# Three mask tiles of a head moved between VectorE and GpSimd, and layer 0's leaky scores and exponentials run two tiles ahead

## The chip, the core and the metric

The kernel runs on one core of one Trainium2 chip. The metric is the device time of one execution in microseconds. All times below are microseconds. PE is TensorE, ACT is ScalarE, DVE is VectorE, POOL is GpSimd, SP is the engine that issues the DMAs.

## What is computed

Eight graphs of 1024 nodes with 256 features go through four attention layers, each masked by the graph's 0/1 adjacency matrix:

```
layer 0: p = fc(x); logits = q(p) + k(p)^T; leaky(masked logits); softmax; out = att @ p + x
layer 1: softmax(masked q k^T / 16) @ x @ Wc, residual, layer norm
layer 2: 8 heads of width 32: softmax(q k^T / sqrt(32) + log(clip(adj))) @ v, Wo, residual, norm
layer 3: norm, 8 heads of width 32, weights * (0.25 + 0.75 adj) renormalised, Wo, residual,
         norm, gelu(h @ Wf1 + bf1) @ Wf2, residual
```

In layers 2 and 3 the kernel uses that the adjacency factor can be multiplied on behind the exponential: probabilities are exp(score) times a mask, and a column of ones beside the values gives their sums.

## The kernel before

The loop is over graphs. Each engine has its program written out by hand in order, and semaphores tie the engines together; an engine works strictly through its own list. A matrix of 1024 x 1024 scores is handled in eight key tiles t of 128 rows, each in two halves c of 512 columns.

**A head** (layers 2 and 3, function `head` of each engine; there are 8 per layer, so 16 per graph and 128 in all). While head h is computed, the row maxima of head h + 2 are prepared. PE's list for a tile t is: at t = 2 one small transpose of the maxima of head h + 1 (`rows_of_maxima`, L686); four products for the maximum of head h + 2 (L675); four score products of head h, two for each half c (L654); and the four products with the values for the tile three behind (`with_values`, L706). Heads 6 and 7 have no maxima to prepare.

ACT takes the exponential of each half of the scores (L916 or L920). Then the mask is multiplied on, either by DVE (L1181, two halves, from the score bank in PSUM into `region_p`) or by POOL (L1453, the whole tile, in `region_p`). `POOL_TILES` says which tiles POOL takes; DVE takes the others. DVE also makes the maxima of head h + 2. On even tiles that is a reduction over 1024 columns (L1195). On odd tiles ("lead tiles") PE computes the difference of the two halves, ACT takes its relu (L929), and DVE adds and reduces 512 columns (L1191). For that difference POOL subtracts keys once a head (`key_difference`, L1446; in heads 0 to 3 of each layer, for head h + 4, it stands between two mask tiles).

The scores of a head rotate through three PSUM banks (`SCORE_BANKS`), and the transpose at t = 2 takes a turn in them too. A half whose mask DVE multiplies on keeps its bank until DVE is through; a half of a POOL tile gives it back when ACT's exponential is done. Counting the ring, the second half of tile t + 1 needs the bank of the first half of tile t; the first half of tile t + 2 needs that of the second half of tile t; behind the transpose (tile 1 to 2) both halves of tile 2 need those of tile 1. At t = 3 ACT also copies the sums of the previous head out of PSUM (`take_sums`, L943), ahead of the relu, and PE's first value product of the head waits for that copy.

**Layer 0** (function `layer0` of ACT and DVE, `attend` of PE). For each tile: POOL prepares a penalty from the adjacency (L1484); DVE adds the key row and takes the maximum (`masked_top`, L1225 to L1231); ACT makes the scaled copy (`slack_of`, L948); DVE takes the leaky score (`leaky`, L1237); ACT takes the exponential (`exp_of`, L953); PE transposes the tile (L614); ACT copies the transpose (`copy_probs`, L895); PE multiplies with the values (L625); DVE scales and adds into `y` (L1254). PE's list is: transpose tile 0, transpose tile 1, values of tile 0, transpose tile 2, values of tile 1, and so on. The transpose of tile t waits for exponential t and for the copy of tile t - 1. The first tiles are begun at the end of the graph before (`layer0_start` on ACT, `start` on DVE), while PE multiplies the last feed-forward products (`ff2`, L565), whose results DVE adds to `y` (L1409).

Of the kernel before, what the change touches and what calls it, by code (L numbers as in the profile page):

```python
# [28 lines left out]
T = N // P  # L29
C = D // P  # L30
HALF = 512
H = 8
# [3 lines left out]
AUG = 3 * DK + 1  # L36
LAG = 3
RING = 4
POOL_TILES = {h: (0, 2, 3, 5, 7) for h in range(H - 2)}
POOL_TILES[H - 2] = (1, 3, 5, 7)  # L40
POOL_TILES[H - 1] = (1, 3, 4, 6)
DVE_TILES = {h: tuple(t for t in range(T) if t not in POOL_TILES[h]) for h in range(H)}
POOL_MASKS = sum(len(POOL_TILES[h]) for h in range(H))
DVE_MASKS = sum(len(DVE_TILES[h]) for h in range(H))


def masks_before(tiles, h, t):

    return sum(len(tiles[g]) for g in range(h)) + tiles[h].index(t)
# [92 lines left out]
def build(nc, a, out):  # L142
    B = out.shape[0]
    with ExitStack() as ctx:
# [190 lines left out]
        def att(b, layer, h, per, c):  # L335


            pair, k = h
            return (b * (2 * H) + pair * 2) * per + (layer * H + k) * per + c
# [20 lines left out]
        def wait_masked(eng, b, layer, h, t, c=1):  # L360
# [3 lines left out]
            else:  # L364
                eng.wait_ge(masked_pool, (b * 2 + layer) * POOL_MASKS + masks_before(POOL_TILES, h, t) + 1)

        def times(b, per):

            return b[0] * per + b[1] * per if isinstance(b, tuple) else b * per
# [13 lines left out]
        def wait_all_emptied(eng, b, name, n):  # L383

            na, nd = emptied_before(name, n - 1)
            last_a = UNITS[PLACE[(name, n - 1)]][2] == "A"
            eng.wait_ge(act_emptied, times(b, N_ACT) + na + last_a)
            eng.wait_ge(dve_emptied, times(b, N_DVE) + nd + (not last_a))
# [481 lines left out]
        def _(act):  # L870
# [18 lines left out]
            def copy_probs(b, layer, t):  # L889

                base = b * 2 * T + layer * T
                act.wait_ge(t_done, base + t + 1)
                act.wait_ge(av_done, base + (t - 1 if t >= 2 else 0))
                n = 1 if layer else 2
                nc.scalar.copy(probs_t[:, t % 2, 0:4 * n, :].rearrange("p t q -> p (t q)"),  # L895
                               flat[:, 4 * HALF:(4 + n) * HALF]).then_inc(t_act, 1)
# [49 lines left out]
            def slack_of(b, t):  # L946
                act.wait_ge(s_ready, times(b, 2 * T) + t + 1)
                nc.scalar.activation(slack[:, t % 2, :], scores[:, t % 3, :], ACT.Identity,  # L948
                                     bias=slack_q[:, t:t + 1], scale=0.01).then_inc(slack_done, 1)

            def exp_of(b, t):
                act.wait_ge(leaky_done, times(b, T) + t + 1)
                nc.scalar.activation(scores[:, t % 3, :], scores[:, t % 3, :], ACT.Exp,  # L953
                                     bias=neg_top[:, t:t + 1], accum_out=denom[:, t:t + 1]).then_inc(p_ready, 1)

            def layer0_start(b):

                for t in range(2):
                    slack_of(b, t)
                exp_of(b, 0)  # L960
                slack_of(b, 2)

            def layer0(b):

                for t in range(T):
                    copy_probs(b, 0, t)
                    if t + 1 < T:
                        exp_of(b, t + 1)
                    if t + 3 < T:
                        slack_of(b, t + 3)  # L970

# [14 lines left out]
            def whole(b, final):  # L986

                layer0(b)

                for half in range(2):  # L990
# [69 lines left out]
                if not final:  # L1060
                    layer0_start((b, 1))
# [14 lines left out]
        def _(dve):  # L1076
# [5 lines left out]
            def then(ins):  # L1082

                steps[0] += 1
                ins.then_inc(dve_step, 1)
                dve.wait_ge(dve_step, body[0] * DVE_STEPS + steps[0])
# [134 lines left out]
            def masked_top(b, t):  # L1221
                s = scores[:, t % 3, :]
                dve.wait_ge(pen_ready, times(b, T) + t + 1)
                dve.sem_inc(passed, 1)
                then(nc.vector.tensor_tensor_reduce(s, s, key_row[:, :], 1.0, LOWEST, ALU.add, ALU.max,  # L1225
                                                    top[:, t:t + 1]))
                then(nc.vector.tensor_scalar(top2[:, t:t + 1], top[:, t:t + 1], q_n[:, t:t + 1], None, ALU.add))

                then(nc.vector.scalar_tensor_tensor(top[:, t:t + 1], top2[:, t:t + 1], 0.01, top2[:, t:t + 1],
                                                    ALU.mult, ALU.max))  # L1230
                nc.vector.tensor_scalar(neg_top[:, t:t + 1], top[:, t:t + 1], -1.0, None, ALU.mult)\  # L1231
                  .then_inc(s_ready, 1)

            def leaky(b, t):
                s = scores[:, t % 3, :]
                dve.wait_ge(slack_done, times(b, T) + t + 1)
                nc.vector.scalar_tensor_tensor(s, s, q_n[:, t:t + 1], slack[:, t % 2, :], ALU.add, ALU.max)\  # L1237
                  .then_inc(leaky_done, 1)

            def layer0(b):  # L1240

                for t in range(T + 1):
                    if t + 1 < T:
                        leaky(b, t + 1)
                    if t + 3 < T:
                        masked_top(b, t + 3)
                    if t > 0:
                        u = t - 1
                        then(nc.vector.reciprocal(rden[:, u:u + 1], denom[:, u:u + 1]))
                        dve.wait_ge(av_done, b * 2 * T + u + 1)  # L1250
                        if u == 0:
                            dve.wait_ge(stored, b * 64)
                            dve.wait_ge(x_biased, b + 1)
                        nc.vector.scalar_tensor_tensor(y[:, u, :], ps[:, 6 + u % 2, 0:D], rden[:, u:u + 1],  # L1254
                                                       x_in[:, u, :], ALU.mult, ALU.add).then_inc(av_taken, 1)

            def start(b, before):

                wait_all_emptied(dve, before, "proj0", T)
                then(nc.vector.tensor_scalar(slack_q[:, :], q_n[:, :], 0.01, None, ALU.mult))  # L1260
                masked_top(b, 0)
                masked_top(b, 1)
                leaky(b, 0)
                masked_top(b, 2)

            def whole(b, final):
# [165 lines left out]
        def _(pool):  # L1432
# [16 lines left out]
            def head(b, layer, h):  # L1449
                for t in POOL_TILES[h]:  # L1450
                    pool.wait_ge(exp_done, att(b, layer, (0, h), 2 * T, 2 * t + 2))
                    p = probs[:, t % RING, :]
                    nc.gpsimd.tensor_tensor(p, p, mask[:, t, :], ALU.mult).then_inc(masked_pool, 1)  # L1453
                    if t == 3 and h < H - 4:
                        key_difference(b, layer, h + 4)

            pool.wait_ge(const_made, CONSTS)
# [119 lines left out]
```

## Time and profile before

| what | value |
|---|---|
| three runs | 4502.41, 4509.72 (median), 4519.51 |
| profiled execution | 4518.37, of which the span of the trace is 4516.6 |
| PE busy | 4107.8 (91%) |
| DVE, ACT, POOL busy | 2837.6 (63%), 2397.0 (53%), 2040.1 (45%) |
| fourth graph, layer 0 (1726.70 to 1763.80) | 37.10, PE busy 33.27, granted clock 0.95 |
| fourth graph, heads of layer 2 (1891.50 to 2008.50) | 117.00, PE busy 113.34, granted clock 0.95 |
| fourth graph, heads of layer 3 (2088.80 to 2204.80) | 116.00, PE busy 114.02, granted clock 0.97 |

Busy time is the union of an engine's instructions; matmuls overlap in their pipeline, so a PE that is shown busy may still be waiting between two of them, and the distance between the starts of like products says more. A granted clock of 1.00 is 2.4 GHz, 0.50 is 1.2 GHz.

### The profile page before, as it was taken

The page shows a single profiled execution, that of the slowest core. Times are in us where ns is not written, and L with a number is a line of the kernel's source. Part 1 is how long each engine was busy: PE and PEld are TensorE (multiplying, and loading weights), DVE is VectorE, ACT ScalarE, POOL GpSimd, SP SyncE. Part 2 cuts the span into 40 slices and gives each one's busy share as a digit, 9 for nine tenths or more (in the row PEclk, how much of TensorE's full clock was granted, in tenths as well). Part 3 has the DMA queues.
Part 4 walks back from the last instruction along what each step waited for, and adds up shares of the span by engine and source line. Part 5 has one row for each costly group of instructions (what it writes and reads, how often), then busy time and mean ns, then how long its engine had stood idle before and what let it go on. Part 6 is the DMA issues. An engine that isn't in the chain of part 4 may idle for free.

```text
span 4516.6 us, 71751 instructions
## 1 busy us (share of the span) xinstructions
PE 4107.8 (91%) x21040; PEld 2196.5 (49%) x21040; DVE 2837.6 (63%) x5536; ACT 2397.0 (53%) x4278; POOL 2040.1 (45%) x1160
## 2 busy tenths in 40 slices
PE   7998999989999899998999989998999989999898
PEld 5534365344754347543475434744347443474334
DVE  3676636766368664686646865468655676556764
ACT  3375633765337653476534765347653566435673
POOL 1184702756027560375503755036640466404663
PEclk9998999999999899998999989999999999999999
DMA  3201102011020110201102011110111101111010
GB/s 105 76 18 31 52 18 68 18 34 50 25 62 18 34 50 29 59 15 36 48 29 59 15 36 47 34 55 15 37 49 36 52 13 39 50 38 48 13 41 15
DMA packets 106304, 176.69 MB, mean 39 GB/s; under 512 B 27296, under 2 KB 50336, under 8 KB 105888
## 3 DMA queue, kind: packets, MB, share of 16 engines
q1 hardware_dynamic: 105888, 171.69, 13.2%
q8 instruction: 195, 3.19, 0.3%
q14 instruction: 221, 1.81, 0.1%
HBM read 83.12 MB, written 8.39 MB: 20 GB/s over the span
## 4 chain that ended last, share of the span: by engine, by line
PE 63%; issue 13%; POOL 10%; DVE 7%; ACT 4%; SPq 1%; DMA 1%; DVEq 0%; POOLq 0%; ACTq 0%
PE ps L706 13%; PE ps L573 9%; PE ps L565 9%; PE ps L625 8%; PE ps L675 8%; PE ps L654 8%; POOL region_p L1453 6%; PE ps L792 4%; PE ps L614 2%; DVE region_p L1181 2%; ACT lead L929 2%; POOL rstd L1465 1%; SPq L475 1%; POOL y_t L1516 1%; DMA region_k<-region_p 1%
## 5 line engine op out<-in xcount | busy, mean ns | idle before, releaser
L1453 POOL TENSOR_TENSOR region_p<-region_p,mask 128x1024 f32<-128x1024 f32 x608 | 1450.9, 2397 | 414.4 <-ACT region_p L920 411.2
L706 PE MATMUL ps<-region_p,shelf 128*64 128x512 f32 x3584 | 951.6, 601 | 5.1 <-ACT o_raw L943 5.1
L920 ACT ACTIVATE region_p<-ps 128x512 f32<-128x512 f32 x1216 | 664.6, 598 | 203.3 <-PE ps L654 203.1
L654 PE MATMUL ps<-region_q,region_k 97*64 97x512 bf16 x4096 | 714.3, 401 | 17.2 <-DVE region_p L1181 16.7
L1191 DVE CUSTOM_DVE_ANT_0 lead<-lead,ps 128x512 bf16<-128x512 bf16 x640 | 429.2, 684 | 394.7 <-ACT lead L929 374.0
L1181 DVE TENSOR_TENSOR region_p<-ps,mask 128x512 f32<-128x512 f32 x832 | 530.3, 680 | 67.9 <-ACT ps L916 67.4
L1195 DVE TENSOR_REDUCE row_max_bf<-ps 128x1 bf16<-128x1024 f32 x384 | 470.2, 1224 | 159.7 <-PE ps L675 159.7
L1465 POOL TENSOR_TENSOR rstd<-var_eps,minus_half 128x2 f32<-128x2 f32 (+1 forms) x160 | 116.7, 729 | 972.9 <-DVE var_eps L1127 972.9
L916 ACT ACTIVATE ps<-ps 128x512 f32<-128x512 f32 x832 | 446.4, 579 | 168.2 <-PE ps L654 161.4
L675 PE MATMUL ps<-region_k,region_q 96*64 96x512 bf16 x2816 | 506.7, 401 | 6.8 <-DVE row_max_bf L1191 6.8
L654 PEld LDWEIGHTS ps<-region_q,region_k 97*64 97x64 bf16 x4096 | 255.6, 112 | 457.8 <-DVE region_p L1181 197.1
L929 ACT ACTIVATE lead<-ps 128x512 bf16<-128x512 f32 x640 | 374.3, 599 | 98.9 <-PE ps L675 89.3
L1446 POOL TENSOR_TENSOR mask_exp<-region_k 96x512 bf16<-96x512 bf16 x128 | 149.8, 1170 | 425.7 <-DMA region_k<-region_p 425.7
L706 PEld LDWEIGHTS ps<-region_p,shelf 128*64 128x64 f32 x3584 | 267.4, 138 | 142.8 <-issue 38.7
L675 PE MATMUL ps<-mask_exp,region_q 96*64 96x512 bf16 x1280 | 262.1, 405 | 62.2 <-DVE row_max_bf L1191 38.8
L675 PEld LDWEIGHTS ps<-region_k,region_q 96*64 96x64 bf16 x2816 | 157.4, 114 | 322.2 <-issue 279.0
L1484 POOL TENSOR_SCALAR region_p<-mask 128x1024 f32<-128x1024 f32 x64 | 79.8, 1246 | 494.1 <-PE ps L614 474.6
L1000 ACT ACTIVATE region_p<-region_p,neg_top 128x1024 f32<-128x1024 f32 x64 | 73.5, 1149 | 350.7 <-DVE neg_top L1301 350.7
L573 PE MATMUL ps<-y_t,w_q 128*128 128x512 f32 x384 | 198.8, 661 | 66.9 <-ACT y_t L877 21.3
L573 PE MATMUL ps<-y_t,wf 128*128 128x512 f32 x512 | 240.7, 631 | 20.3 <-ACT y_t L877 13.4
L625 PE MATMUL ps<-values,region_k 128*128 128x256 f32 x1024 | 237.8, 388 | 0.0
L792 PE MATMUL ps<-y_t,region_q 128*128 128x512 f32 x512 | 229.7, 594 | 6.4 <-DVE shelf L1279 6.4
(160 smaller groups left out, 5779.7 us busy)
## 6 DMA issues: line engine op xcount, KB each, us to landing
mask<-in_adj SPq DMA_DIRECT2D x64, 512.0 KB, 6.7
mask<-in_adj_t SPq DMA_DIRECT2D x64, 512.0 KB, 3.5
y_t<-o_raw SPq DMA_DIRECT2D x224, 64.0 KB, 2.0
sums_t<-o_raw SPq DMA_DIRECT2D x224, 64.0 KB, 2.0
region_q<-region_p SPq DMA_DIRECT2D x192, 64.0 KB, 2.0
region_k<-region_p SPq DMA_DIRECT2D x192, 64.0 KB, 2.0
region_q<-sums_t SPq DMA_DIRECT2D x192, 64.0 KB, 2.0
region_k<-sums_t SPq DMA_DIRECT2D x192, 64.0 KB, 2.0
```

Source lines behind the costliest of these rows:

```text
L573: last = nc.tensor.matmul(ps[:, bank, :], weight[:, c, m * P:(m + 1) * P], y_t[:, c, half * HALF:(half + 1) * HALF], start=(c == 0), stop= ...
L625: last = nc.tensor.matmul(ps[:, 6 + (t - 1) % 2, 0:D], probs_t[:, (t - 1) % 2, k, :], (values0, values)[layer][:, k, :], start=(k == 0), s ...
L654: last = nc.tensor.matmul(ps[64 * m:64 * m + 64, BANKS["scores", h, t, c], :], k_aug[0:AUG, h, t * P + 64 * m:t * P + 64 * m + 64], q_aug[ ...
L675: last = nc.tensor.matmul(ps[64 * m:64 * m + 64, 2 * (t % 2) + c, :], q_aug[0:AUG - 1, n, t * P + 64 * m:t * P + 64 * m + 64], keys, start ...
L706: last = nc.tensor.matmul(ps[64 * c:64 * c + 64, VALUE_BANK, :], values_and_one, probs[:, t % RING, c * HALF:(c + 1) * HALF], start=(t == ...
L916: nc.scalar.activation(scores_t, scores_t, ACT.Exp, scale=DK ** -0.5).then_inc(exp_done, 1)
L920: nc.scalar.activation(probs[:, t % RING, c * HALF:(c + 1) * HALF], scores_t, ACT.Exp, scale=DK ** -0.5).then_inc(exp_done, 1)
L929: nc.scalar.activation(lead[:, t % 2, :], ps[:, 2 * (t % 2), :], ACT.Relu).then_inc(lead_ready, 1)
L1181: nc.vector.tensor_tensor(probs[:, t % RING, cut], ps[:, BANKS["scores", h, t, c], :], mask[:, t, cut], ALU.mult).then_inc(masked_dve, 1)
L1191: nc.vector.tensor_tensor_reduce(lead[:, t % 2, :], lead[:, t % 2, :], ps[:, 2 * (t % 2) + 1, :], 1.0, LOWEST, ALU.add, ALU.max, row_max_b ...
L1195: nc.vector.tensor_reduce(row_max_bf[i][:, t:t + 1], flat[:, (t % 2) * N:(t % 2 + 1) * N], AX.X, ALU.max)\
L1453: nc.gpsimd.tensor_tensor(p, p, mask[:, t, :], ALU.mult).then_inc(masked_pool, 1)
```

## The change

In heads 0 to 5 POOL takes tiles 0, 1, 2, 4, 6 where it took 0, 2, 3, 5, 7, so DVE masks 3, 5, 7 (the fourth, sixth and eighth) where it masked 1, 4, 6. Heads 6 and 7 keep their lists. The key difference stands behind POOL's second mask tile (tile 1) where it stood behind its third (tile 3). In layer 0 DVE's leaky score and ACT's exponential are issued one tile earlier in the order, and those of tile 1 move to the end of the graph before.

The constant, and POOL's list of a head:

```diff
-POOL_TILES = {h: (0, 2, 3, 5, 7) for h in range(H - 2)}
+POOL_TILES = {h: (0, 1, 2, 4, 6) for h in range(H - 2)}
...
                     nc.gpsimd.tensor_tensor(p, p, mask[:, t, :], ALU.mult).then_inc(masked_pool, 1)
-                    if t == 3 and h < H - 4:
+                    if t == POOL_TILES[h][1] and h < H - 4:
                         key_difference(b, layer, h + 4)
```

ACT, the end of a graph and layer 0:

```diff
                 for t in range(2):
                     slack_of(b, t)
-                exp_of(b, 0)
+                for t in range(2):
+                    exp_of(b, t)
                 slack_of(b, 2)
...
                 for t in range(T):
                     copy_probs(b, 0, t)
-                    if t + 1 < T:
-                        exp_of(b, t + 1)
+                    if t + 2 < T:
+                        exp_of(b, t + 2)
                     if t + 3 < T:
                         slack_of(b, t + 3)
```

DVE, layer 0 and the end of a graph:

```diff
                 for t in range(T + 1):
-                    if t + 1 < T:
-                        leaky(b, t + 1)
+                    if t + 2 < T:
+                        leaky(b, t + 2)
                     if t + 3 < T:
                         masked_top(b, t + 3)
                     if t > 0:
...
                 masked_top(b, 0)
                 masked_top(b, 1)
                 leaky(b, 0)
+                leaky(b, 1)
                 masked_top(b, 2)
```

DVE's list in a steady head, from the end of tile 1's maximum before (`ISA row_max_bf` is the read-out of the maximum; REGISTER_ALU and bare ISA rows set up waits):

```order
L1191 ISA lead,row_max_bf<-lead,ps 128x512
L1191 ISA row_max_bf 128x1
L1176 REGISTER_ALU
L1179 ISA
L1181 TENSOR_TENSOR region_p<-ps,mask 128x512
L1179 REGISTER_ALU
L1181 TENSOR_TENSOR region_p<-ps,mask 128x512
L1187 REGISTER_ALU
L1195 TENSOR_REDUCE row_max_bf<-ps 128x1
```

The same place now (line numbers are one higher):

```order
L1192 ISA row_max_bf 128x1
L1188 REGISTER_ALU
L1196 TENSOR_REDUCE row_max_bf<-ps 128x1
L1188 REGISTER_ALU
L1190 REGISTER_ALU
L1192 ISA lead,row_max_bf<-lead,ps 128x512
L1192 ISA row_max_bf 128x1
L1180 ISA
L1182 TENSOR_TENSOR region_p<-ps,mask 128x512
L1180 REGISTER_ALU
L1182 TENSOR_TENSOR region_p<-ps,mask 128x512
```

The two mask products left tile 1 and stand behind the lead maximum of tile 3, the short form of the maximum.

POOL's list at the beginning of the first head before: mask tiles 0, 2, 3, then the key difference, then tile 5.

```order
L1453 TENSOR_TENSOR region_p<-region_p,mask 128x1024 [waits exp_done]
L1451 REGISTER_ALU
L1453 TENSOR_TENSOR region_p<-region_p,mask 128x1024 [waits exp_done]
L1451 REGISTER_ALU
L1453 TENSOR_TENSOR region_p<-region_p,mask 128x1024 [waits exp_done]
L1446 TENSOR_TENSOR mask_exp<-region_k 96x512 [waits aug_loaded4]
```

And now, where the mask tiles are 0, 1, the key difference, and 2:

```order
L1455 TENSOR_TENSOR region_p<-region_p,mask 128x1024 [waits exp_done]
L1453 REGISTER_ALU
L1455 TENSOR_TENSOR region_p<-region_p,mask 128x1024 [waits exp_done]
L1448 TENSOR_TENSOR mask_exp<-region_k 96x512 [waits aug_loaded4]
L1453 REGISTER_ALU
L1455 TENSOR_TENSOR region_p<-region_p,mask 128x1024 [waits exp_done]
```

The key difference came one mask tile forward, and three neighbouring tiles now follow each other on POOL.

ACT's list from the end of a graph (`layer0_start`) into the next graph's layer 0, before:

```order
L948 ACTIVATE sums_t<-region_p,slack_q 128x1024 x2
L953 ACTIVATE region_p,denom<-region_p,neg_top 128x1024
L948 ACTIVATE sums_t<-region_p,slack_q 128x1024
L1070 UNCONDITIONAL_BRANCH
L1070 ISA
L895 COPY region_k<-ps 128x1024
```

And now:

```order
L948 ACTIVATE sums_t<-region_p,slack_q 128x1024 x2
L953 ACTIVATE region_p,denom<-region_p,neg_top 128x1024 x2
L948 ACTIVATE sums_t<-region_p,slack_q 128x1024
L1071 UNCONDITIONAL_BRANCH
L1071 ISA
L895 COPY region_k<-ps 128x1024
```

A second exponential, that of tile 1, stands ahead of the loop's branch; inside the loop every exponential is of one tile later than before.

## Rows read from the trace of the kernel before

**Rows 1.** Page, part 5, DVE's mask products: busy, mean ns | idle before, releaser.
```profile
L1181 DVE TENSOR_TENSOR region_p<-ps,mask 128x512 f32<-128x512 f32 x832 | 530.3, 680 | 67.9 <-ACT ps L916 67.4
```

**Rows 2.** PE's waits, whole span: total, times, longest.
```profile
PE ps L614 <- ACT region_p L953: 27.8, 16, 3.6
```

**Rows 3.** Timeline, PE, heads 1 to 6: start, length, count [idle before].
```profile
1908.43 0.60 PE L654 MATMUL ps<-region_q,region_k 97*64 97x512 bf16 x4
...
1938.64 0.60 PE L654 MATMUL ps<-region_q,region_k 97*64 97x512 bf16 x4
...
1940.37 0.60 PE L654 MATMUL ps<-region_q,region_k 97*64 97x512 bf16 x4
...
1941.76 0.22 PE L686 MATMUL ps<-ident_bf,row_max_bf 128*8 128x128 bf16 x1
1941.90 0.62 PE L675 MATMUL ps<-region_k,region_q 96*64 96x512 bf16 x4
...
1944.63 0.60 PE L654 MATMUL ps<-region_q,region_k 97*64 97x512 bf16 x4
...
1946.54 0.61 PE L654 MATMUL ps<-region_q,region_k 97*64 97x512 bf16 x4
...
1951.89 0.76 PE L654 MATMUL ps<-region_q,region_k 97*64 97x512 bf16 x4
...
1983.74 0.62 PE L654 MATMUL ps<-region_q,region_k 97*64 97x512 bf16 x4
```

**Rows 4.** Timeline, DVE, tiles 1 and 3 of head 3.
```profile
1941.14 0.69 DVE L1191 CUSTOM_DVE_ANT_0 lead<-lead,ps 128x512 bf16<-128x512 bf16 x1 [1.07 <-ACT lead L929]
...
1941.76 1.28 DVE L1181 TENSOR_TENSOR region_p<-ps,mask 128x512 f32<-128x512 f32 x2
...
1945.75 0.69 DVE L1191 CUSTOM_DVE_ANT_0 lead<-lead,ps 128x512 bf16<-128x512 bf16 x1 [1.58 <-ACT lead L929]
```

**Rows 5.** Timeline, POOL, head 3: key difference, then tile 7 and the next tile 0.
```profile
1948.95 1.15 POOL L1446 TENSOR_TENSOR mask_exp<-region_k 96x512 bf16<-96x512 bf16 x1
...
1953.55 4.67 POOL L1453 TENSOR_TENSOR region_p<-region_p,mask 128x1024 f32<-128x1024 f32 x2 [1.14 <-ACT region_p L920]
```

**Rows 6.** Timeline, all engines, layer 0 of the fourth graph.
```profile
1726.69 1.06 PE L614 MATMUL ps<-ident,region_p 128*128 128x128 f32 x8 [1.18 <-DVE y L1409]
1727.79 1.01 ACT L895 COPY region_k<-ps 128x1024 f32<-128x1024 f32 x1 [23.51 <-PE ps L614]
...
1728.54 1.53 DVE L1237 SCALAR_TENSOR_TENSOR region_p<-region_p,q_n,sums_t 128x1024 f32<-128x1024 f32 x1 [2.29 <-issue]
1730.00 1.21 DVE L1225 CUSTOM_DVE_ANT_0 region_p<-region_p,key_row 128x1024 f32<-128x1024 f32 x1
1730.11 1.15 ACT L953 ACTIVATE region_p<-region_p,neg_top 128x1024 f32<-128x1024 f32 x1 [1.30 <-DVE region_p L1237]
...
1731.40 1.97 PE L614 MATMUL ps<-ident,region_p 128*128 128x128 f32 x8 [3.64 <-ACT region_p L953]
...
1731.88 1.15 ACT L948 ACTIVATE sums_t<-region_p,slack_q 128x1024 f32<-128x1024 f32 x1 [0.53 <-DVE neg_top L1231]
...
1755.17 1.04 PE L614 MATMUL ps<-ident,region_p 128*128 128x128 f32 x8
...
1759.50 1.04 PE L614 MATMUL ps<-ident,region_p 128*128 128x128 f32 x8
```

**Rows 7.** Windows: length, busy of PE, PEld, DVE, ACT, POOL, PEclk, DMA.
```profile
1704.30:1725.50 21.20, 21.20 (x99) 18.34 (x97) 2.08 (x3) 0.00 (x0) 0.00 (x0) 1.00 0.12 39
...
1731.40:1734.80 3.40, 3.40 (x12) 3.09 (x13) 1.63 (x4) 2.54 (x3) 1.05 (x1) 0.51 0.01 2
```

**Rows 8.** Line L1237 (leaky), whole span: duration in ns min/median/max.
```profile
L1237 DVE SCALAR_TENSOR_TENSOR region_p<-region_p,q_n,sums_t x64: 1274/1277/2045, 45.3 to 3988.4; 128x1024 f32<-128x1024 f32 x64
```

**Rows 9.** Timeline, POOL's penalty and DVE's leaky score side by side.
```profile
1743.02 1.05 POOL L1484 TENSOR_SCALAR region_p<-mask 128x1024 f32<-128x1024 f32 x1 [2.57 <-PE ps L614]
...
1743.10 2.03 DVE L1237 SCALAR_TENSOR_TENSOR region_p<-region_p,q_n,sums_t 128x1024 f32<-128x1024 f32 x1
```

## The prediction

> **What bounds the kernel now.** I read first the page, then the distances between like products of PE in the timeline, because PE's busy share hides short waits, and then the list of waits.
>
> In a head PE has a fixed list for a tile. Where nothing holds it, the score products of neighbouring tiles start 1940.37 - 1938.64 = 1.73 us apart [rows 3]; eight such tiles are 13.84. Five heads of the fourth graph, from the first product of head 1 to that of head 6, take 1983.74 - 1908.43 = 75.31, or 15.06 each [rows 3]. So 1.22 of a head is not plain product work. Of this 0.14 is the small transpose (1941.76 to 1941.90), and 0.18 is the longer tile 3 (1944.63 to 1946.54, 1.91), where the first value product waits until ScalarE has copied out the sums of the head before [rows 3]. The other 0.90 is PE waiting for a score bank that VectorE still reads: at tile 2 (two times), and behind tiles 4 and 6 (the four score products of tile 7, at 1951.89, last 0.76 instead of 0.60 [rows 3]). The reader should see that VectorE is not full here, but late: its mask product stands behind a maximum in its list.
>
> In layer 0 the plain distance of two transposes of PE is 1759.50 - 1755.17 = 4.33, one transpose and one value product of a tile [rows 6]. But at its start PE transposes tile 0 at 1726.69 and tile 1 only at 1731.40, after 3.64 idle, ended by ScalarE's exponential of tile 1 [rows 6]. That wait and its smaller sisters are 27.8 us over the eight graphs [rows 2]. Directly behind it the granted clock is 0.51 for 3.40 us, which is the lower level of 1.2 GHz, with PE busy all through [rows 7]; so the gap is paid again, by 1.7.
>
> **The change in the heads.** The number of mask products stays; nothing is added or removed, five tiles on GpSimd and three on VectorE. What changes is which maximum stands ahead of a VectorE mask. At tiles 3, 5 and 7 it is the short lead maximum. Tile 1 of before shows that very pair: the lead maximum starts 1941.14 - 1940.37 = 0.77 behind the tile's first score product and the masks 0.62 later [rows 3, 4]. One mask half takes 0.68 [rows 1], so the first half's bank is free about 2.07 behind the tile's start. PE wants it for the second half of the next tile, at 1.73 + 0.2 = 1.93 (the second pair of a tile follows the first by some 0.2, as four products last 0.60). With a little hand-over that is a wait of 0.16, at tiles 5 and 7. At tile 3 the copy of the sums delays the relu, so the lead maximum starts at 1945.75 - 1944.63 = 1.12 [rows 3, 4]; the bank is free at 2.42, wanted at 1.91 + 0.2, a wait of 0.33. The second halves of the masks are wanted a tile later and hold nobody. A tile without mask on VectorE gives its bank back at the exponential, so tile 2's two waits go.
>
> A head is then 13.84 + 0.14 + 0.18 + 0.33 + 0.16 + 0.16 = 14.81, which saves 0.25. Six heads in each of 16 passes are 96, so **24 us**. Lower bound 0, if the three new waits are each twice as long; upper bound 0.90 a head or 86, if none is left. The value follows the row that shows the same pair of instructions, so I stay near the lower third.
>
> GpSimd has the same work in another rhythm. Its mask of a tile starts 1953.55 - 1951.89 = 1.66 behind the tile's first score product, and two in a row take 4.67, 2.34 each [rows 3, 5]. In heads 0 to 3 it now does tile 0, tile 1, the key difference (1.15 [rows 5]) and tile 2 without a break: 1.66 + 2.34 + 2.34 + 1.15 + 2.34 = 9.83 behind the head's start. The value product of tile 2 is issued in tile 5, at 5 x 1.73 + 0.14 + 0.18 + 0.33 + 0.16 + 0.43 = 9.89, the last 0.43 being the four score products. So that move costs nothing, but with 0.06 to spare: the cover is the three tiles between a mask and its value product. Queued behind it on GpSimd are tiles 4 and 6, wanted at tile 7 and in the next head; both have over a microsecond.
>
> **The change in layer 0.** The leaky score and exponential of tile 1 move into the time in which PE multiplies the feed-forward output: of 21.20 us there PE is busy for all, VectorE for 2.08, ScalarE and GpSimd for none [rows 7]. They cost about 1.28 [rows 8] and 1.15 [rows 6] and are hidden whole; without that cover they would be in front of the first transpose, 2.4 a graph. VectorE's additions to the output, queued behind, are the three instructions of that row and have 6 to 7 us each.
>
> In the loop, for the fourth graph: the transpose of tile 1 no longer waits for an exponential, only for the copy of tile 0, which ends at 1727.79 + 1.01 = 1728.80 [rows 6]. It starts near 1728.87 instead of 1731.40, and the values of tile 0 follow to 1728.87 + 4.33 = 1733.20. What is late next is the copy of tile 1: on ScalarE it stands behind the scaled copy of tile 3, which ends at 1731.88 + 1.15 = 1733.03 [rows 6] as before. So tile 2 is transposed at about 1733.03 + 1.01 = 1734.04, after a new wait of 0.8. From there PE could go at 4.33, to tile 7 at 1734.04 + 5 x 4.33 = 1755.69, against 1759.50 [rows 6]: 3.81 earlier. This already has the half clock gone, as the gap is cut from 3.64 to about 1.1; if the clock falls all the same, the wait for the copy swallows part, and about 2.8 is left.
>
> Now a chain must keep pace with 4.33: scaled copy, leaky score, masked maximum, next scaled copy. It is 1.15 + 1.28 + (1731.88 - 1730.00 = 1.88) = 4.31 [rows 6, 8]. It just fits. Not all eight graphs have the gap in full: the listed 27.8 is 0.95 of eight times 3.64 although it holds smaller waits of later tiles too [rows 2, 6]; I take 0.9. So 8 x 3.81 x 0.9, or **27 us**; bounds 0 (below) and 35 (all waits of 27.8 gone, and half the clock loss).
>
> A rule for that chain: where the leaky score runs beside GpSimd's penalty that began 0.08 earlier it takes 2.03, against 1.28 alone [rows 8, 9]. The Trainium skill, "SBUF — State Buffer", section "Who interferes with whom", says that a VectorE instruction with two SBUF inputs and a GpSimd instruction that reads SBUF exclude each other, whichever starts first holding on to the end. The trace agrees in kind, though 0.75 is less than the whole 1.05 of the penalty. By that rule the masked maximum, which here has two SBUF inputs and now starts beside the penalty, could lose as well; the sum by it is the second rival's. In the fourth graph the penalty of tile 4 would start about 0.1 after the masked maximum of tile 3, and then it is GpSimd that is late, which nobody feels.
>
> **Sum.** 24 + 27 = 51 from 4518.4 of the profiled execution (span 4516.6): 4467. The median of the three runs, 4509.7, is 8.7 below that execution, so I forecast **4459 us**. A measurement here tells about 0.5%, 22 us, from no change.
>
> **Rivals.**
> 1. The heads gain nothing: the waits at tiles 3, 5, 7 come to the 0.90 they replace, 0.3 each. For it: tile 3 already has 0.33. Against it: tile 1's row. 4510 - 27 = 4483.
> 2. Layer 0 gains nothing: the chain of 4.31 is lengthened by contention, 0.75 in each of five tiles, or 3.8 a graph. For it: the rows with 2.03. Against it: the order of starts. 4510 - 24 = 4486.
> 3. Both of these: about 4508, no change.
> 4. Slower: GpSimd's burst in heads 0 to 3. It has 0.06 to spare; each further lateness is paid by PE in 64 heads. From 51 / 64 = 0.8 it outweighs everything; with the whole key difference exposed, 1.15 x 64 = 74, and the time is 4510 + 74 - 51 = 4533. Against it: the 1.14 of idle time ahead of tile 7 [rows 5] shows that GpSimd enters a head without debt.
> 5. More: half of the 0.65 of new waits stays away, because VectorE comes to the lead maximum with less behind it than in tile 1: 0.32 x 96 = 31 more, 4428.
>
> **Chances.** Forecast 0.56, rival 1 0.10, rival 2 0.13, rival 3 0.06, rival 4 0.05, rival 5 0.10. The range leaves out rivals 3 and 4 and half of 5: 4432 to 4492; the forecast's own is 4442 to 4476. Faster than 4487 needs the forecast, rival 1, rival 5 or half of rival 2: 0.77 after some allowance for what I overlook; within 0.5% 0.18; slower 0.05.
>
> **What would show it.** Right: heads 1 to 4 at 14.8 with the score waits only behind tiles 3, 5, 7, the one behind 3 longest; value products of tile 2 with almost no wait for GpSimd; PE's second transpose of layer 0 about 2.2 behind the first, the third about 5.1 behind the second, no half clock there. Wrong: value products of tile 2 released by GpSimd; the masked maximum longer than 1.3; transposes more than 4.4 apart; waits behind tiles 5 and 7 above 0.3.

## The result, and the profile after

The changed kernel takes 4489.26 us (median of 7 runs, 4485.44 to 4492.06) against 4509.72 (7 runs, 4502.41 to 4519.51) for the kernel before: ratio 0.9951, interval 0.9941 to 0.9961. The gain is 20 us, where 51 were forecast. The time lies in the range that was given, near its upper end, but that is no support for the working: the gain is less than half of the forecast, and both of its parts came out smaller.

The profiled execution is 4490.39 with a span of 4488.6, so the two profiled spans differ by 28.0; that is more than the 20 of the medians because the profiled execution of before lies 8.7 above its median. By stages, as distances of like PE products summed over all eight graphs: from the first to the last transpose of layer 0, 260.8 became 247.0 (-13.8, forecast -27). Head 0 of layers 2 and 3 together lost 9.7, and heads 1 to 5 lost 1.7 (forecast for all six: -24). All other stages together lost some 3.

PE's list of waits has a row for score products (L654) that wait for VectorE's masks. The row of before is:

```profile
PE ps L654 <- DVE region_p L1181: 16.7, 82, 1.2
```

and after:

```profile
PE ps L614 <- ACT region_k L895: 19.5, 38, 1.2
...
PE ps L654 <- DVE region_p L1182: 15.0, 80, 0.2
```

The last row is almost what it was, in total and in count: PE is shown waiting for masks as often as before. The row of [rows 2], transposes that wait for the exponential, is gone; the first row here, transposes that wait for the copy, stands in its place.

**A head after.** PE's timeline of head 3, to be read against [rows 3]; the first and last lines are the first score products of heads 1 and 6:

```profile
1894.72 0.81 PE L654 MATMUL ps<-region_q,region_k 97*64 97x512 bf16 x4
...
1925.03 0.81 PE L654 MATMUL ps<-region_q,region_k 97*64 97x512 bf16 x4
...
1926.96 0.60 PE L654 MATMUL ps<-region_q,region_k 97*64 97x512 bf16 x4
1927.39 1.02 PE L706 MATMUL ps<-region_p,shelf 128*64 128x512 f32 x4
1928.35 0.22 PE L686 MATMUL ps<-ident_bf,row_max_bf 128*8 128x128 bf16 x1
...
1928.95 0.60 PE L654 MATMUL ps<-region_q,region_k 97*64 97x512 bf16 x4
1929.39 1.02 PE L706 MATMUL ps<-region_p,shelf 128*64 128x512 f32 x4
1930.25 0.38 PE L675 MATMUL ps<-mask_exp,region_q 96*64 96x512 bf16 x2
...
1932.59 0.39 PE L654 MATMUL ps<-region_q,region_k 97*64 97x512 bf16 x2
1933.17 0.41 PE L654 MATMUL ps<-region_q,region_k 97*64 97x512 bf16 x2 [0.19 <-DVE region_p L1182]
...
1934.71 0.60 PE L654 MATMUL ps<-region_q,region_k 97*64 97x512 bf16 x4
...
1936.43 0.81 PE L654 MATMUL ps<-region_q,region_k 97*64 97x512 bf16 x4
...
1938.37 0.60 PE L654 MATMUL ps<-region_q,region_k 97*64 97x512 bf16 x4
...
1970.04 0.62 PE L654 MATMUL ps<-region_q,region_k 97*64 97x512 bf16 x4 [0.16 <-DVE row_max_bf L1192]
```

Five heads take 1970.04 - 1894.72 = 75.32, against 75.31 in [rows 3]. Subtract 1.73 from each distance of neighbouring tiles: behind tile 3 it is 1934.71 - 1932.59 - 1.73 = 0.39; behind tile 5 it is 1938.37 - 1936.43 - 1.73 = 0.21, seen also in the 0.81 of the four products; behind tile 7 it is 1926.96 - 1925.03 - 1.73 = 0.20. The places and the order are those forecast (0.33, 0.16, 0.16). The distance of tiles 1 and 2, which holds the transpose and no longer a wait, is 1928.95 - 1926.96 = 1.99, so the transpose costs 0.26 and not 0.14. The rows show the other 0.10: from the value products (L706) to the next work it is 1928.35 - 1927.39 = 0.96 ahead of the transpose, and 1930.25 - 1929.39 = 0.86 in the tile without one.

**Layer 0 after**, fourth graph, all engines, to be read against [rows 6]:

```profile
1715.61 1.06 PE L614 MATMUL ps<-ident,region_p 128*128 128x128 f32 x8 [1.17 <-DVE y L1411]
...
1717.86 1.94 PE L614 MATMUL ps<-ident,region_p 128*128 128x128 f32 x8 [1.19 <-ACT region_k L895]
...
1723.61 1.04 PE L614 MATMUL ps<-ident,region_p 128*128 128x128 f32 x8
1723.65 1.22 DVE L1226 CUSTOM_DVE_ANT_0 region_p<-region_p,key_row 128x1024 f32<-128x1024 f32 x1
1724.84 1.05 POOL L1486 TENSOR_SCALAR region_p<-mask 128x1024 f32<-128x1024 f32 x1 [3.80 <-PE ps L614]
1724.91 0.21 DVE L1228 TENSOR_SCALAR top<-top,q_n 128x1 f32<-128x1 f32 x1
1725.16 0.73 DVE L1230 SCALAR_TENSOR_TENSOR top<-top 128x1 f32<-128x1 f32 x1
...
1728.31 1.07 PE L614 MATMUL ps<-ident,region_p 128*128 128x128 f32 x8 [0.20 <-ACT region_k L895]
...
1733.04 1.06 PE L614 MATMUL ps<-ident,region_p 128*128 128x128 f32 x8 [0.21 <-ACT region_k L895]
...
1739.48 0.16 DVE L1230 SCALAR_TENSOR_TENSOR top<-top 128x1 f32<-128x1 f32 x1
...
1742.13 1.04 PE L614 MATMUL ps<-ident,region_p 128*128 128x128 f32 x8
...
1746.46 1.04 PE L614 MATMUL ps<-ident,region_p 128*128 128x128 f32 x8
```

The second transpose is 2.25 behind the first, as forecast. The third is 5.75 behind the second where 5.17 was forecast, the next three 4.70, 4.73 and 4.73 apart, and only the last two 4.36 and 4.33. The stretch is 1746.46 - 1715.61 = 30.85, against 32.81 before and 29.0 forecast. The one-column step L1230 (maximum of x and 0.01 x) takes 0.16 alone; beside the penalty of GpSimd (POOL 1724.84 + 1.05 = 1725.89) it takes 0.73 and ends at 1725.89 too. The long leaky score, which in [rows 8, 9] took up to 2045 ns, is now held in three of its 64 instructions only, and for less:

```profile
L1238 DVE SCALAR_TENSOR_TENSOR region_p<-region_p,q_n,sums_t x64: 1276/1284/1515, 44.6 to 3958.4; 128x1024 f32<-128x1024 f32 x64
```

The windows of the same graph (columns as in [rows 7]), first the feed-forward products, then the time behind the second transpose:

```profile
1693.30:1714.50 21.20, 21.13 (x98) 18.25 (x97) 2.11 (x4) 1.03 (x1) 0.00 (x0) 1.00 0.12 40
1717.30:1720.70 3.40, 2.84 (x11) 2.68 (x12) 3.15 (x5) 1.66 (x3) 1.32 (x2) 0.50 0.02 5
```

The lower clock has not gone. It begins 1717.30 - 1715.61 = 1.69 behind the first transpose, where it began 1731.40 - 1726.69 = 4.71 behind it [rows 6, 7], and fills 3.40 again. So it is in five of the seven graphs behind the first; in the sixth and the eighth graph the clock stays full through layer 0.

### The profile page after: what moved, and what is told of

Its sections match the earlier page's. It is cut to its first block, busy times and chain, and to the rows that moved or that the text cites. A ratio compares the mean times of both kernels' runs of the same rounds, so it can differ in the third digit from the quotient of the medians.

```text
span 4488.6 us, 71744 instructions
## 1 busy us (share of the span) xinstructions
PE 4091.6 (91%) x21040; PEld 2185.7 (49%) x21040; DVE 2848.5 (63%) x5536; ACT 2393.8 (53%) x4278; POOL 2023.5 (45%) x1160
## 4 chain that ended last, share of the span: by engine, by line
PE 58%; issue 15%; POOL 12%; DVE 7%; ACT 5%; SPq 1%; DMA 1%; DVEq 0%; POOLq 0%; ACTq 0%
PE ps L706 10%; PE ps L573 9%; PE ps L565 9%; POOL region_p L1455 8%; PE ps L675 7%; PE ps L625 7%; PE ps L654 7%; PE ps L792 4%; PE ps L614 2%; ACT lead L929 2%; POOL rstd L1467 1%; DVE region_p L1182 1%; SPq L475 1%; ACT region_p L920 1%; POOL mask_exp L1448 1%
## 5 line engine op out<-in xcount | busy, mean ns | idle before, releaser
L706 PE MATMUL ps<-region_p,shelf 128*64 128x512 f32 x3584 | 948.2, 600 | 6.2 <-ACT o_raw L943 5.1
L654 PE MATMUL ps<-region_q,region_k 97*64 97x512 bf16 x4096 | 711.7, 400 | 20.5 <-DVE region_p L1182 15.0
L654 PEld LDWEIGHTS ps<-region_q,region_k 97*64 97x64 bf16 x4096 | 256.1, 113 | 438.8 <-DVE region_p L1182 161.3
L706 PEld LDWEIGHTS ps<-region_p,shelf 128*64 128x64 f32 x3584 | 264.4, 138 | 150.8 <-issue 34.7
L1486 POOL TENSOR_SCALAR region_p<-mask 128x1024 f32<-128x1024 f32 x64 | 69.2, 1081 | 485.5 <-PE ps L614 464.2
```

What stands on the lines that cost most here:

```text
L654: last = nc.tensor.matmul(ps[64 * m:64 * m + 64, BANKS["scores", h, t, c], :], k_aug[0:AUG, h, t * P + 64 * m:t * P + 64 * m + 64], q_aug[ ...
L706: last = nc.tensor.matmul(ps[64 * c:64 * c + 64, VALUE_BANK, :], values_and_one, probs[:, t % RING, c * HALF:(c + 1) * HALF], start=(t == ...
```

## The experiments

Ratios are to the kernel before, run on the same chip beside each. Its medians there were 4509.7 (the first four runs told here), 4511.81 (the next four) and 4506.72 (the last two).

**1. The layer 0 part alone.** The key difference and `POOL_TILES` as before; the rest of the change stays.

```diff
-POOL_TILES = {h: (0, 1, 2, 4, 6) for h in range(H - 2)}
+POOL_TILES = {h: (0, 2, 3, 5, 7) for h in range(H - 2)}
...
-                    if t == POOL_TILES[h][1] and h < H - 4:
+                    if t == 3 and h < H - 4:
```

> Only the layer 0 part of the change; the heads' mask tiles and the key difference as before. Theory one (the heads exchange one set of waits for another of equal sum, so the gain is layer 0's): transposes of layer 0 from first to last tile 30.9 a graph as in the changed kernel, time within 6 of the changed kernel, about 4490. Rival (the gain is the heads', through head 0): about 4500 or more, half the gain.

Measured: 4503.2, ratio 0.9981 (0.9972 to 0.9989). In its trace the first-to-last transposes of layer 0 sum to 246.8, the gain of the whole change, while heads 1 to 5 stay at 602.0 and 601.7 per layer (601.8 before). So the stage agrees with the theory, but the time does not: about 4490 was expected, and the median is only 6.5 lower than before. The two profiled executions, 4501.53 and 4518.37, differ by 16.8, of which 14.0 are layer 0's, and on this chip the executions of the kernel before alone spread over 17 (4503.48 to 4520.62). By itself a total time does not decide this.

**2. The head part alone.** The same two lines as in the change; `layer0`, `layer0_start` and `start` as before.

> Only the heads' part of the change; layer 0 as before. Theory one: heads 1 to 5 take 75.0 to 75.3 together as in both kernels, time within 6 of before, about 4508. Rival: 4498 or less.

Measured: 4526.74 (4503.59 to 4530.91), ratio 1.002 (1.0004 to 1.0036). Heads 1 to 5 take 600.4 in each layer, 1.4 less than before, or 2.8 for both (1.7 in the whole change, 20 forecast), and head 0 of the two layers together 6.8 less: the steady heads gain next to nothing here too. Stages whose code is as before change in the profiled execution: 7.0 more from layer 0 to the heads, 5.0 more between the two layers of heads, 4.0 more in layer 0, and 4.6 less in heads 6 and 7 of layer 2. The mean granted clock of the execution is 0.949, where before it is 0.953; for a PE that is busy throughout that is worth (0.953 - 0.949) x 4516 = 18 us, an estimate, of the size of the 16 that three of these stages lost. The expected 4508 was missed by 19, and the two parts do not add up to the whole: 1.002 x 0.9981 = 1.000, and the whole is 0.9951.

**3. The one-column step with a scalar operand.** The changed kernel; only the instruction of L1230 has another form, with the same result.

```diff
-then(nc.vector.scalar_tensor_tensor(top[:, t:t + 1], top2[:, t:t + 1], 0.01, top2[:, t:t + 1], ALU.mult, ALU.max))
+then(nc.vector.tensor_scalar(top[:, t:t + 1], top2[:, t:t + 1], 0.01, top2[:, t:t + 1], ALU.mult, ALU.max))
```

> The changed kernel, with the one-column step of the masked maximum (0.01 x or x, the larger) written so that the second operand is a per-partition scalar in place of a second input tile; the same numbers come out. Theory one (that step stands still while GpSimd's penalty runs): the step is 0.16 to 0.22 everywhere, transposes of layer 0 come at 4.33 to 4.4 in place of 4.73, 1.1 a graph less, 8 in all, about 4481. Rival (the loop is paced by ScalarE's copy behind the scaled copy, whatever VectorE does): the distances stay 4.7 and the time 4489.

Measured: 4476.58, ratio 0.9925 (0.9912 to 0.9938). First the line in the changed kernel (min/median/max in ns), then here:

```profile
L1230 DVE SCALAR_TENSOR_TENSOR top<-top x64: 159/161/935, 42.5 to 3956.9; 128x1 f32<-128x1 f32 x64
```

```profile
L1230 DVE TENSOR_SCALAR top<-top x64: 212/214/216, 42.8 to 3944.6; 128x1 f32<-128x1 f32 x64
```

It is slower alone and is never held. Behind the third transpose the distances are now all 4.33:

```profile
1711.53 1.07 PE L614 MATMUL ps<-ident,region_p 128*128 128x128 f32 x8 [1.17 <-DVE y L1411]
1713.79 1.94 PE L614 MATMUL ps<-ident,region_p 128*128 128x128 f32 x8 [1.19 <-ACT region_k L895]
1719.56 1.04 PE L614 MATMUL ps<-ident,region_p 128*128 128x128 f32 x8
...
1741.20 1.04 PE L614 MATMUL ps<-ident,region_p 128*128 128x128 f32 x8
```

That is 29.67 a graph, 239.3 in all: 7.7 less than the changed kernel, 21.5 less than before. What is left over 29.0 is the 5.77 between the second and the third transpose, at the lower clock. (The medians differ by 12.7; the part beyond 7.7 lies in stages with the same code.)

**4. The mask ahead of the maximum in VectorE's list.** The changed kernel; in `head` of VectorE the block that makes the maximum of head h + 2 moves behind the block of the mask.

```diff
-                    if h < H - 2:
-                        maximum(b, layer, (0, h + 2), h % 2, t)
...
+                    if h < H - 2:
+                        maximum(b, layer, (0, h + 2), h % 2, t)
```

> The changed kernel, with VectorE's mask products of a tile ahead of the maximum of that tile in its list. Theory one (TensorE waits for the bank because the mask stands behind the lead maximum and ScalarE's relu): the waits behind tiles 5 and 7 go and the one behind tile 3 falls to about 0.1, a head of 14.98 falls by 0.5 to 0.7; in heads 0 to 3 the value product of tile 2 then waits some 0.5 for GpSimd, which has the key difference ahead of it; time 4440 to 4465. Rival (VectorE has too much work in the tile, whatever the order): heads stay at 15.0, time 4489, or longer because the maxima come late.

Measured: 4474.46, ratio 0.992 (0.9906 to 0.9933). PE's score products of head 3 and the first of head 4:

```profile
1920.18 0.60 PE L654 MATMUL ps<-region_q,region_k 97*64 97x512 bf16 x4
...
1934.81 0.60 PE L654 MATMUL ps<-region_q,region_k 97*64 97x512 bf16 x4
```

The head takes 14.63, where it took 15.07; over heads 1 to 4 of this layer it is 14.55 to 14.80. So most of the waits can be had, when the mask does not stand behind a maximum: behind tiles 5 and 7 some 0.06 are left, behind tile 3 0.23. But a new wait appears in PE's list, once in each of the 16 passes, at the start of head 6:

```profile
PE ps L654 <- DVE row_max_bf L1192: 27.1, 16, 1.7
```

Head 6 waits for the last maximum of head 5, which this order makes later.

**5. The same, but not in the last tile of head 5.** There the maximum stays first.

```diff
+                    early = h == H - 3 and t == T - 1
+                    if early:
+                        maximum(b, layer, (0, h + 2), h % 2, t)
...
+                    if h < H - 2 and not early:
```

> The changed kernel with VectorE's masks ahead of the maximum, but at tile 7 of head 5 the maximum first as it was. Theory one (in the kernel with all masks first TensorE waits 1.4 at the start of head 6, whose first bank needs the last maximum of head 7, and that maximum had been put behind two masks): tile 7 of head 5 falls from 3.15 to about 1.65, 16 times, and the time from 4474 to about 4450. Rival (the wait comes from head 6's own first mask on VectorE behind head 5's last): it stays above 2.5 and the time at 4474.

Measured: 4454.34 (4454.06 to 4455.98), ratio 0.9871 (0.9856 to 0.9886). Heads 1 to 5 take 584.5 and 585.3 per layer, 32.1 less than in the changed kernel, and the 27.1 of the last row are gone (2.2 are left, as in the changed kernel).

**6. Runs 3 and 5 together, and GpSimd's key difference two mask tiles later.**

```diff
-                    if t == POOL_TILES[h][1] and h < H - 4:
+                    if t == POOL_TILES[h][3] and h < H - 4:
```

> The kernel with masks ahead of the maximum except in the last tile of head 5, the one-column step of layer 0 with one input tile, and GpSimd's key difference behind its fourth mask tile (tile 4) in place of its second. Theory one adds up what was measured apart: 4450 - 12 for the one-column step, and about 5 for the value product of tile 2, which stood 0.05 behind GpSimd in heads 1 to 3: 4430 to 4440. Rival (the parts shift each other against the clock and do not add): 4445 or more.

Measured: 4450.57 (4449.81 to 4452.21), ratio 0.9863 (0.9848 to 0.9878), the lowest time of all and ahead of both kernels, though its interval overlaps that of run 5. The forecast of 4430 to 4440 was missed. Layer 0 (235.8) holds its gain, and the heads (584.6 and 585.4) stand as in run 5, so the later key difference gave nothing. The stretch between the two layers of heads, with the code of run 5, takes 9.6 more; the mean clock fell from 0.955 to 0.952, which is some 0.003 x 4450 = 13 us.

**7, 8. PE's first transpose ahead of half of the additions.** PE waits there for two of the four feed-forward results to be taken and for the others ahead of the next transpose: run 7 on the changed kernel, run 8 on run 6.

```diff
-                pe.wait_ge(ff2_emptied, b * 4)
+                pe.wait_ge(ff2_emptied, b * 4 - 2)
...
+                    if t == 1:
+                        pe.wait_ge(ff2_emptied, b * 4)
```

> The changed kernel, with TensorE's first transpose of layer 0 waiting only for the two feed-forward results whose banks it takes, not for all four. Theory one (TensorE's idle 1.2 ahead of and 1.2 behind the first transpose leaves the clock at its lower level when tile 1 comes): the transpose starts 1.1 earlier, the lower clock behind it goes in most graphs, 8 to 14 less, about 4478. Rival (from tile 2 on everything is paced by VectorE's first leaky score in the loop, which does not move): no more than 0.3 a graph, 4487.

> The combined kernel with the early first transpose too. Theory one: 5 to 12 below the combined kernel, about 4427. Rival: the same as the combined kernel within 3.

Measured: 4494.9, ratio 0.9965 (0.9951 to 0.9979), and 4464.24, ratio 0.989 (0.9874 to 0.9907): both longer than the kernels they were built on, though for run 7 the two intervals overlap. Transposes of run 7:

```profile
1716.42 1.06 PE L614 MATMUL ps<-ident,region_p 128*128 128x128 f32 x8 [0.31 <-issue]
1718.68 1.06 PE L614 MATMUL ps<-ident,region_p 128*128 128x128 f32 x8 [1.19 <-ACT region_k L897]
1725.28 1.40 PE L614 MATMUL ps<-ident,region_p 128*128 128x128 f32 x8 [2.08 <-ACT region_k L897]
1731.32 1.04 PE L614 MATMUL ps<-ident,region_p 128*128 128x128 f32 x8
```

The first wait went (1.17 to 0.31), a gap of 2.08 came ahead of the third transpose, and the lower clock moved behind that one: 6.60 and 6.04 between transposes. The theory that taking the first gap away would keep the clock up fell.

**9, 10. The gaps around the first transpose filled with unread products.** This adds work: two products ahead of the first transpose and two behind it, whose results nobody reads; run 9 on run 3, run 10 on run 6.

```diff
+                def idle_products(bank):
+                    for _ in range(2):
+                        nc.tensor.matmul(ps[:, bank, 0:D], ident[:, :], wf2[:, 0, :], start=True, stop=True)
+                idle_products(0)
                 pe.wait_ge(ff2_emptied, b * 4)
...
+                    if t == 1:
+                        idle_products(6)
```

> The kernel with the one-column step changed, and with products on TensorE whose results nobody reads: two ahead of the first transpose of layer 0 and two behind it, in the time in which TensorE otherwise idles (about 0.9 of 1.2 each). They add work and take none away. Theory one (the lower clock that comes 2 behind the first transpose follows from that idle time): the lower clock there goes in most graphs, first to last transpose falls from 29.67 to about 29.0 to 29.2, the time by 3 to 6 to about 4472. Rival (the clock's fall does not hang on those two gaps): 29.67 stays or grows by the added work, 4476 to 4482.

> The combined kernel with the same products in the gaps. Theory one: a few us below the combined kernel, if the lower clock does not only move to another place; total time at the lower clock below the 430 of the combined kernel. Rival: within 4 of it or above, and the total of time at the lower clock unchanged.

Measured: 4469.06, ratio 0.9911 (0.9896 to 0.9927), and 4451.15, ratio 0.9873 (0.9855 to 0.9891). The transposes of run 9, and its window from before the first of them to the third:

```profile
1713.29 1.06 PE L614 MATMUL ps<-ident,region_p 128*128 128x128 f32 x8 [0.31 <-issue]
1715.55 1.06 PE L614 MATMUL ps<-ident,region_p 128*128 128x128 f32 x8 [0.33 <-ACT region_k L902]
1720.72 1.06 PE L614 MATMUL ps<-ident,region_p 128*128 128x128 f32 x8 [0.66 <-ACT region_k L902]
...
1742.40 1.04 PE L614 MATMUL ps<-ident,region_p 128*128 128x128 f32 x8
```

```profile
1711.80:1720.70 8.90, 7.63 (x42) 6.01 (x41) 4.91 (x8) 4.30 (x5) 2.94 (x2) 1.00 0.11 36
```

The clock does not fall in layer 0 of any graph (in the first graph it is still at the lower level until 1.33 behind the first transpose), the third transpose follows 5.17 behind the second, and the stretch is 1742.40 - 1713.29 = 29.11, where 29.0 was forecast. So without PE's two idle gaps of 1.2, one on each side of the first transpose, the clock stays up there in seven graphs of seven behind the first, in run 9 and in run 10. The gaps alone do not bring its fall. Run 6 has both (1.18 and 1.19 in the fourth graph), and its clock falls in two graphs of the seven; in run 3 it falls in all seven. Run 6, fourth graph, from the first transpose to the third, 5.17 behind the second:

```profile
1702.30:1709.80 7.50, 5.59 (x33) 4.68 (x33) 4.23 (x7) 4.30 (x5) 2.94 (x2) 1.00 0.12 40
```

What decides between these cases no run shows. In run 10 layer 0 takes 232.3, as in run 9 (232.0) and 3.5 less than in run 6, and the whole gains nothing over run 6: the stretch from layer 0 to the heads of layer 2, with the same code, takes 8.8 more. The theory expected a few us less and is not borne out there.

## Why the prediction missed

**The heads: the step that failed is "a head is then 13.84 + 0.14 + 0.18 + 0.33 + 0.16 + 0.16 = 14.81".** Its mechanism held. VectorE reaches the lead maximum of tile 5 at 1935.48 - 1934.71 = 0.77 behind the tile's start and the mask 0.61 later, as read from tile 1 of before:

```profile
1935.48 0.69 DVE L1192 CUSTOM_DVE_ANT_0 lead<-lead,ps 128x512 bf16<-128x512 bf16 x1 [0.63 <-ACT lead L929]
...
1936.09 1.28 DVE L1182 TENSOR_TENSOR region_p<-ps,mask 128x512 f32<-128x512 f32 x2
```

Two sizes were off, each by about 0.13. The three waits are 0.39 + 0.21 + 0.20 = 0.80 and not 0.65. The transpose costs 0.26 and not 0.14, because I took the distance from its start to the next start and not what the whole tile grows by; so of the 0.90 that I called waits 0.12 was the transpose, which stays. These 0.15 and 0.12 use up the whole 0.25 of the forecast. Rival 1 is what happened in heads 1 to 5: waits of the same sum at other places. Run 4 shows what holds them: the mask behind any maximum, the short one too.

Head 0 did gain, 9.7 in 16 passes. In layer 2 of the fourth graph its first tiles run at the lower clock (four score products last 1.07 instead of 0.60), before as after; the largest part of its gain there is that this ends sooner, which makes the distance of its fifth and sixth tile 2.09 in place of 2.47. Over the 16 passes head 0 runs 132.6 at the lower clock before and 123.5 after; half of that difference, 4.5 of the 9.7, is an estimate of what the clock gave. The forecast had 4 for this head, from waits, and nothing for the clock.

**GpSimd's burst: right.** It was to cost nothing. The three masks and the key difference follow each other without a break, and tile 2 is done in time:

```profile
1926.69 4.67 POOL L1455 TENSOR_TENSOR region_p<-region_p,mask 128x1024 f32<-128x1024 f32 x2 [1.31 <-ACT region_p L920]
1931.30 1.17 POOL L1448 TENSOR_TENSOR mask_exp<-region_k 96x512 bf16<-96x512 bf16 x1
1932.41 4.70 POOL L1455 TENSOR_TENSOR region_p<-region_p,mask 128x1024 f32<-128x1024 f32 x2
```

The first of the last two halves its 4.70, so tile 2 ends near 1934.76, 9.73 behind the head's start; PE does not want it before the value products in tile 5's turn, which start at 1935.14, behind the score products of 1934.71. Over heads 1 to 3 of both layers of this graph the spare time is 0.26 to 0.52, more than the 0.06 I had, because PE is later. Rival 4 did not come. In run 4, where PE is faster, it is 0.05 to 0.23; where it is 0.05, in heads 1 and 3 of layer 2, the distance behind tile 5 is 1.78 instead of 1.73, and the next one shorter by as much.

**Layer 0: "it just fits" is the step that failed, and "this already has the half clock gone" with it.** The work of tile 1 that moved under the feed-forward products costs nothing there (window above, PE 21.13 of 21.20). The second transpose went where it was to go. Then the fourth graph gained 32.81 - 30.85 = 1.96 instead of 3.81. Two things took 1.78 of the 1.85 that are missing, and they overlap.

First the chain of 4.31 had 0.02 to spare, and it got a hold that I did not price: 0.62 to 0.73 in L1230 instead of 0.16. That cost 0.37, 0.40, 0.40 and 0.03 over four transposes, 1.20 together. It is rival 2's mechanism at a third of its price (3.8), in another instruction than I named: the masked maximum stayed at 1.22, as the penalty began (1724.84) only when it was ending (1724.87). The Trainium skill, "SBUF — State Buffer", section "Who interferes with whom", has it that a VectorE instruction with two SBUF inputs shuts out a GpSimd instruction that reads SBUF and the other way round, the earlier one holding on to its end. By that rule the trace agrees: the step with two SBUF inputs, started 0.32 behind the penalty, ends with it. The instruction ahead of it (L1228, 0.21, whose second number is a scalar operand) lies inside the same penalty and is not held, and run 3 shows the step itself free in that form. The other way round stands in the sixth graph: a penalty that begins 0.21 behind the masked maximum takes 1.90 instead of 1.05. I had searched for the rule's victim among the long instructions; it was the shortest of the chain.

Second, the lower clock stayed: 5.75 in place of 5.17, which is 0.58. I had made its fall depend on the gap of 3.64; it fell in most graphs behind two gaps of 1.2 around short work. Runs 3 and 9 take the two away one after the other: 30.85, 29.67, 29.11, and what is left is the forecast's 29.0. The shares hold in this order only. In the sixth graph of the changed kernel, which has the hold and the full clock, the third transpose (2832.80) still comes 5.58 behind the second (2827.21), and the stretch is 30.73:

```profile
2832.80 1.06 PE L614 MATMUL ps<-ident,region_p 128*128 128x128 f32 x8 [1.06 <-ACT region_k L895]
```

```profile
2826.90:2832.80 5.90, 4.52 (x25) 3.82 (x25) 4.49 (x7) 3.46 (x5) 2.27 (x2) 1.00 0.01 4
```

The hold makes the copy late there too, and PE waits for it. With the hold alone the step is 5.58, with the lower clock alone 5.77 (run 3), with both 5.75, with neither 5.17. So in the changed kernel the hold is the larger loss, and a full clock without the rewritten step gives little (30.73 against 30.85). The prediction had a gain of about 2.8 left for the case that the clock falls all the same; run 3, which has the fall and not the hold, gains 32.81 - 29.67 = 3.14.

**The totals.** Runs 2, 6 and 10 show that stage gains do not add up in this kernel: stages whose code is the same change their time by 4 to 10, and their time at the lower clock changes with it. From layer 0 to the heads that time is 65.8 in run 2 where it was 48.4 before (the stretch takes 7.0 more), and 66.6 in run 10 where it is 47.7 in run 6 (8.8 more); between the two layers of heads it is 119.3 in run 6 where it is 96.7 in run 5 (9.6 more). The sum of the forecast had no term for that. Why the lower clock lands in those stages, and not in others, stays open, and so does the part of run 1's gain that its median does not show.

## What to carry to other kernels

A wait that is moved to another tile is worth only the difference of two waits: price both from the growth of the whole tile, not from the start of one instruction to the next. Where a chain must keep pace with 0.02 to spare, go through its shortest instructions too and look which of them share inputs with a neighbour engine's long one. Count a gain of less than a per cent by stage, with the granted clock beside it, and put the work that gives back a buffer ahead of work that only prepares the next head.

## What the runs showed that was not expected

- A step of 128 x 1 elements on VectorE took 0.16 alone and up to 0.94 (935 ns, the longest of its 64) with GpSimd's penalty beside it, each time to the penalty's end; with its second input as a scalar operand 0.21 in all cases.
- A held instruction does not lose the whole hold. In the changed kernel, penalty and leaky score at the start of the fourth graph's layer 0 are

```profile
1716.87 1.05 POOL L1486 TENSOR_SCALAR region_p<-mask 128x1024 f32<-128x1024 f32 x1 [48.43 <-PE ps L614]
...
1717.48 1.51 DVE L1238 SCALAR_TENSOR_TENSOR region_p<-region_p,q_n,sums_t 128x1024 f32<-128x1024 f32 x1 [2.32 <-issue]
```

  The score ends 1718.99 - 1717.92 = 1.07 behind the penalty, and alone it takes 1.28: some 0.2 of it passes while it is held. In [rows 9] it is 2.03 - 0.97 = 1.06. So those 2.03 were a full hold, to the end of the penalty, and not the partial one that the prediction saw in them.
- An edit that left layer 0 as it was (run 2) spread the time of the same kernel over 27 us (4503.59 to 4530.91). Its seven longest executions, from 4526.72 on, have a mean granted clock of 0.945 or 0.946, its four shortest, up to 4507.75, of 0.951 or 0.952. The profiled one (4517.14, 0.949) lies between them, so no trace shows where the longest lose their time.
